# Sorting edges in 128 lanes, with the comparison row in PSUM

**Trace summary.** One profiled execution on the slowest core, in us unless ns is written; L12 is line 12 of the kernel. 1 busy time (PEld: TensorE's weight loads), 2 busy tenths in 40 slices (PEclk: granted clock), 3 DMA queues, 4 the chain that ended last, 5 costly groups with the idle time before them and its releaser, 6 DMA issues.

```text
span 13065.9 us, 340043 instructions
## 1 busy us (share of the span) xinstructions
PE 9068.9 (69%) x126398; PEld 6436.3 (49%) x126399; DVE 9398.4 (72%) x22760; ACT 3242.0 (25%) x7842; POOL 5775.5 (44%) x5063
## 2 busy tenths in 40 slices
PE   2444444440057877787787788888899999999885
PEld 2333333330046766676776777777344444444332
DVE  7555555553776676676667667666999999999996
ACT  0000000001832121221212212221333333333332
POOL 3888888881021121122112112211666666666662
PEclk9999999998588897897788789888555555555555
DMA  4111111113864564474455447454111111111111
GB/s 149 19 19 19 19 19 19 19 18 108 290 213 135 150 180 128 134 203 133 131 166 165 131 141 203 142 150 133 37 34 32 31 31 32 31 32 32 31 30 21
DMA packets 591014, 1212.38 MB, mean 93 GB/s; under 512 B 167006, under 2 KB 225123, under 8 KB 580074
## 3 DMA queue, kind: packets, MB, share of 16 engines
q1 hardware_dynamic: 433752, 1057.68, 25.0%
q0 software_dynamic: 147856, 70.36, 7.3%
q10 hardware_dynamic: 8348, 67.94, 2.2%
HBM read 1051.10 MB, written 140.43 MB: 91 GB/s over the span
## 4 chain that ended last, share of the span: by engine, by line
PE 33%; DVE 22%; issue 17%; DMA 3%; POOL 1%; DVEq 1%; ACT 1%; SPq 0%; POOLq 0%; ACTq 0%
PE psum L1692 9%; PE psum L1724 8%; PE psum L1771 6%; PE psum L1707 6%; DVE space L1265 4%; DVE space L1297 2%; PE psum L1810 2%; DMA space<-src_rows 2%; DVE space L1234 2%; DVE space L1301 2%; DVE space L1306 2%; PE psum L1797 1%; DVE space L1312 1%; DVE space L1261 1%; PE psum L1781 1%
## 5 line engine op out<-in xcount | busy, mean ns | idle before, releaser
L1810 PE MATMUL psum<-w_mix,space 65*128 65x448 f32 x4144 | 3283.2, 973 | 390.4 <-DVE space L1265 316.7
L728 POOL DMA_INDIRECT space<-feature_table,space x2000 | 2429.9, 1215 | 616.0 <-issue 615.7
L651 POOL TENSOR_TENSOR claim_out<-claim_in 128x1 f32<-128x1 f32 x447 | 100.1, 224 | 5837.3 <-DMA table<-space 3006.0
L660 POOL DMA_INDIRECT slots<-space x1600 | 2259.9, 1412 | 463.1 <-issue 463.1
L1810 PEld LDWEIGHTS psum<-w_mix,space 65*128 65x128 f32 x4144 | 1306.1, 330 | 1724.8 <-issue 1355.1
L1445 ACT ACTIVATE space<-psum 128x375 f32<-128x375 f32 x2400 | 948.3, 435 | 3076.0 <-PE psum L1692 3052.1
L1068 DVE TENSOR_TENSOR space<-psum,space 128x320 f32<-128x320 f32 x2400 | 1065.8, 485 | 811.5 <-PE psum L1707 798.1
L1724 PE MATMUL psum<-space 128*128 128x96 bf16 x24000 | 1296.3, 207 | 256.7 <-issue 193.5
L1692 PE MATMUL psum<-space 128*32 128x125 fp8e4 x72000 | 1350.7, 227 | 149.8 <-issue 147.9
L1629 PE MATMUL psum<-space 125*125 125x100 bf16 x1600 | 387.8, 313 | 1474.5 <-DVE space L885 1336.5
L1724 PEld LDWEIGHTS psum<-space 128*128 128x128 fp8e4 x24000 | 1104.3, 97 | 416.1 <-issue 292.2
(11 more groups left out here) (267 smaller groups left out, 12267.9 us busy)
## 6 DMA issues: line engine op xcount, KB each, us to landing
space<-marks SPq DMA_DIRECT2D x2400, 320.0 KB
space<-src_rows SPq DMA_DIRECT2D x102, 640.0 KB, 4.7
marks<-space SPq DMA_DIRECT2D x100, 640.0 KB, 3.2
space<-distances ACTq DMA_DIRECT2D x100, 640.0 KB
space<-block_ids SPq DMA_DIRECT2D x202, 195.3 KB
slots<-space SPq DMA_DIRECT2D x82, 448.0 KB, 6.2
space<-feature_table,space POOLq DMA_INDIRECT x2072, 2.7
slots<-space POOLq DMA_INDIRECT x1640, 2.6
```

The costliest lines, as they stand in the source:

```text
L660: g.indirect_dma_start(out=slots, out_offset=bass.IndirectOffsetOnAxis(ap=stage_row[:, s, c:c + 1], axis=0), in_=stage[:, s, c, :], in_off ...
L728: g.indirect_dma_start(out=gathered_rows[0:SLOTS, half, t, :], out_offset=None, in_=feature_table, in_offset=bass.IndirectOffsetOnAxis(ap= ...
L1810: last = mm(radial[:, t, 0:MIX_S + MIX_V], hidden[:, slot, t * LANES:(t + 1) * LANES], w2_mix[:, :], start=True, stop=True)
```

**Old kernel.**

| What | Value |
|---|---|
| Time, median of 3 runs (lowest to highest) | 13060.87 us (13036.92 to 13063.01) |
| Profiled execution: its time / its span | 13067.59 us / 13065.9 us |
| TensorE busy (matmul) | 9068.9 us, 69% of the span |
| VectorE busy | 9398.4 us, 72% |
| ScalarE busy | 3242.0 us, 25% |
| GpSimd busy | 5775.5 us, 44% |

**Task.**

```python
def _max_cut_grad(x, src, dst, edge_weight, num_nodes):
    msg = x[src] * edge_weight[:, None]
    return jax.ops.segment_sum(msg, dst, num_segments=num_nodes)
...
def lift_step(h, wb):
    W, b = wb
    g = _l2_normalize(_max_cut_grad(h, src, dst, edge_weight, N))
    out = jnp.concatenate([h, g], axis=1) @ W + b
    return (_l2_normalize(out), None)
...
h = jnp.maximum(_layernorm(x, axis=-1), 0.0)
x = x + _L0_gnn_ref(h, edge_index, edge_weight, L0_gnn_lift_W, L0_gnn_lift_b, L0_gnn_proj_W, L0_gnn_proj_b)
h = jnp.maximum(_layernorm(x, axis=-1), 0.0)
x = x + _L1_gnn_ref(h, edge_weight, edge_attr_3, edge_index, L1_gnn_w1, L1_gnn_b1, L1_gnn_w2, L1_gnn_b2)
```

**Change tried.** Edges now lie in 128 lanes of 1568 columns (196 turns). 1562 columns are full; the last 64 edges fill half of one more column, and the rest is padding whose block is -1 and whose row is the trash row. The last 64 edges come in four transfers of their own, which wait until the pads have been written. A scatter writes 128 rows instead of 125. The row of numbers 0 to 99 and the lane number, against which VectorE compares, are copied once into PSUM bank 5 and read from there; the lane comparison, before an operation of a tile with a per-partition scalar, becomes an operation of two tiles.

```diff
--- before.py
+++ after.py
@@ -42,9 +42,11 @@
     assert NODE_LANES * BLOCKS == N and BLOCKS == 100
     BLOCKS_PADDED = -(-BLOCKS // 8) * 8
     ROWS = LANES * BLOCKS_PADDED
-    EDGE_LANES = 125
-    EDGE_COLS = E // EDGE_LANES
-    assert EDGE_LANES * EDGE_COLS == E
+    EDGE_LANES = LANES
+    FULL_COLS = E // EDGE_LANES
+    REST = E - FULL_COLS * EDGE_LANES
+    EDGE_COLS = -(-(FULL_COLS + 1) // 16) * 16
+    assert REST == LANES // 2 and EDGE_COLS - FULL_COLS <= 8
 
 
 
@@ -251,7 +253,8 @@
         carve.at = attr_at + 3 * EDGE_COLS
         empty_recs = carve(FILL, REC)
         prepared_at = carve.at
-        dst_in, src_in, int_a = (carve(EDGE_COLS)[0:EDGE_LANES].bitcast(I32) for _ in range(3))
+        dst_words, src_words, int_words = (carve(EDGE_COLS) for _ in range(3))
+        dst_in, src_in, int_a = (t.bitcast(I32) for t in (dst_words, src_words, int_words))
         weight_in, work_a, work_b = (carve(EDGE_COLS)[0:EDGE_LANES] for _ in range(3))
         dst_lane, weight, src_lane, dst_block = (edge_recs[:, :, k] for k in (0, 1, 2, REC - 2))
         unit = edge_recs[:, :, FRAME - 1:FRAME + 2]
@@ -361,6 +364,8 @@
 
         ids_psum = banks(0, 4)
         same, looked_up = banks(0, 2)[0:EDGE_LANES], banks(2, 2)[0:EDGE_LANES]
+        block_numbers = psum[:, 5 * BANK:5 * BANK + BLOCKS]
+        lane_number = psum[0:BLOCKS, 5 * BANK + BLOCKS:5 * BANK + BLOCKS + 1]
         pair_counts = psum[0:BLOCKS, 4 * BANK:4 * BANK + QUAD_COLS]
         list_ranks = psum[:, 7 * BANK:7 * BANK + TURN]
         list_counts = psum[:, 7 * BANK + TURN:7 * BANK + 2 * TURN]
@@ -379,6 +384,7 @@
 
         edges_loaded = sem("edges_loaded")
         attr_loaded = sem("attr_loaded")
+        pads_ready = sem("pads_ready")
         x_loaded = sem("x_loaded")
         params_loaded = sem("params_loaded")
         cleared = sem("cleared")
@@ -499,10 +505,18 @@
 
         @block.sync
         def _(sp):
-            sp.dma_start(dst_in, dst.rearrange("(p c) -> p c", p=EDGE_LANES)).then_inc(edges_loaded, 16)
-            sp.dma_start(src_in, src.rearrange("(p c) -> p c", p=EDGE_LANES)).then_inc(edges_loaded, 16)
-            sp.dma_start(weight_in, edge_weight.rearrange("(p c) -> p c", p=EDGE_LANES)).then_inc(edges_loaded, 16)
-            sp.dma_start(attr, edge_attr.rearrange("(p c) k -> p c k", p=EDGE_LANES)).then_inc(attr_loaded, 16)
+            full = FULL_COLS * EDGE_LANES
+            for to, edges in ((dst_in, dst), (src_in, src), (weight_in, edge_weight)):
+                sp.dma_start(to[:, 0:FULL_COLS], edges[0:full].rearrange("(p c) -> p c", p=EDGE_LANES)
+                             ).then_inc(edges_loaded, 16)
+            sp.dma_start(attr[:, 0:FULL_COLS, :], edge_attr[0:full, :].rearrange("(p c) k -> p c k", p=EDGE_LANES)
+                         ).then_inc(attr_loaded, 16)
+            sp.wait_ge(pads_ready, 4)
+            for to, edges in ((dst_in, dst), (src_in, src), (weight_in, edge_weight)):
+                sp.dma_start(to[0:REST, FULL_COLS:FULL_COLS + 1], edges[full:E].rearrange("(p c) -> p c", p=REST)
+                             ).then_inc(edges_loaded, 16)
+            sp.dma_start(attr[0:REST, FULL_COLS:FULL_COLS + 1, :], edge_attr[full:E, :].rearrange("(p c) k -> p c k", p=REST)
+                         ).then_inc(attr_loaded, 16)
 
             sp.wait_ge(empty_ready, 6)
             with sp.Fori(0, FILLS, 1) as i:
@@ -754,14 +768,15 @@
         @block.vector
         def _(dve):
             v = nc.vector
+            for t, value in ((dst_words[:, FULL_COLS:EDGE_COLS], 0.0), (src_words[:, FULL_COLS:EDGE_COLS], 0.0),
+                             (weight_in[:, FULL_COLS:EDGE_COLS], 0.0), (attr[:, FULL_COLS:EDGE_COLS, :], 1.0)):
+                v.memset(t, value).then_inc(pads_ready, 1)
             for t in (zeros, xs, weights2):
                 v.memset(t[tuple(slice(None) for _ in t.shape)], 0.0).then_inc(cleared, 1)
             for at, value in ((slice(0, 1), 0.0), (slice(1, 2), -1.0), (slice(2, 3), 0.0), (slice(3, 4), -1.0),
                               (slice(4, BLOCK_AT), 0.0), (slice(BLOCK_AT, REC), -1.0)):
                 v.memset(empty_recs[:, :, at], value).then_inc(empty_ready, 1)
             step = Chain(dve, "sort_steps")
-            step(v.memset(block_f[:, EDGE_COLS:ID_COLS], -1.0))
-            step(v.memset(src_block[:, EDGE_COLS:ID_COLS], -1.0))
             dve.wait_ge(constants_ready, 10)
             v.tensor_copy(before_bf[:, :], before[:, :]).then_inc(bf_ready, 1)
             v.tensor_copy(ones_bf[:, :], ones[:, :]).then_inc(bf_ready, 1)
@@ -790,7 +805,7 @@
             v.engine_nop().then_inc(quad_added, 2)
             v.engine_nop().then_inc(spill_sums_added, 2)
 
-            dve.wait_ge(edges_loaded, 48)
+            dve.wait_ge(edges_loaded, 96)
 
             def split(nodes, lane, blk):
                 step(v.tensor_copy(work_a, nodes))
@@ -806,6 +821,12 @@
 
             dst_blk, src_blk = block_f[:, 0:EDGE_COLS], src_block[:, 0:EDGE_COLS]
             split(dst_in, dst_lane, dst_blk)
+
+            def clear_pads(blocks):
+                step(v.memset(blocks[REST:LANES, FULL_COLS:FULL_COLS + 1], -1.0))
+                step(v.memset(blocks[:, FULL_COLS + 1:ID_COLS], -1.0))
+
+            clear_pads(block_f)
             v.engine_nop().then_inc(blocks_ready, 1)
             split(src_in, src_lane, src_blk)
             step(v.scalar_tensor_tensor(src_row, src_lane, float(BLOCKS_PADDED), src_blk, ALU.mult, ALU.add))
@@ -827,7 +848,11 @@
             step(v.scalar_tensor_tensor(base_row, work_a, float(STEPS * UNIT_TILES - UNIT_TILES), base_row,
                                         ALU.mult, ALU.add))
 
-            dve.wait_ge(attr_loaded, 16)
+            clear_pads(src_block)
+            step(v.tensor_copy(base_row[REST:LANES, FULL_COLS:FULL_COLS + 1], trash_row[REST:LANES, 0:1]))
+            step(v.tensor_copy(base_row[:, FULL_COLS + 1:EDGE_COLS], trash_row[:, 1:EDGE_COLS - FULL_COLS]))
+
+            dve.wait_ge(attr_loaded, 32)
             step(v.tensor_tensor(unit, attr, attr, ALU.mult))
             v.tensor_reduce(work_a, unit, AX, ALU.add).then_inc(lengths_squared, 1)
             dve.wait_ge(lengths_ready, 1)
@@ -861,18 +886,21 @@
 
             def marks_of(out_marks, blocks, at, lanes):
                 return v.tensor_tensor(
-                    out_marks, columns[0:lanes, 0:BLOCKS].rearrange("p (a n) -> p a n", a=1).to_broadcast(
+                    out_marks, block_numbers[0:lanes, :].rearrange("p (a n) -> p a n", a=1).to_broadcast(
                         [lanes, TURN, BLOCKS]),
                     blocks[:, at].rearrange("p (t a) -> p t a", a=1).to_broadcast([lanes, TURN, BLOCKS]), ALU.is_equal)
 
             def mark_turn(slot, turn, loaded):
                 dve.wait_ge(ids_loaded[slot], loaded)
-                v.tensor_scalar(dst_turned[:, slot, :], id_ring[:, slot, :], own_lane[0:BLOCKS, 0:1], None, ALU.is_equal
+                v.tensor_tensor(dst_turned[:, slot, :], id_ring[:, slot, :],
+                                lane_number.to_broadcast([BLOCKS, TURN * EDGE_LANES]), ALU.is_equal
                                 ).then_inc(dst_turned_ready, 1)
                 at = bass.ds(turn * TURN, TURN)
                 marks_of(dst_marks[:, slot, :, :], block_f, at, EDGE_LANES)
                 marks_of(src_marks[:, slot, :, :], src_block, at, EDGE_LANES).then_inc(columns_marked, 1)
 
+            v.tensor_copy(block_numbers, columns[:, 0:BLOCKS])
+            v.tensor_copy(lane_number, own_lane[0:BLOCKS, 0:1])
             v.memset(run_list[:, :], 0.0)
             step(v.engine_nop())
             mark_turn(0, 0, 16)
```

**Forecast.** The prediction took GpSimd to bound the sort loop: 13061 - 765 for the loop + 15 for the preparation = 12311 us, leaned up to 12325 us. It gave 8 chances in 10 for 12260 to 12460 us.

**After the run.**

| | before | after |
|---|---|---|
| Time, median of 4 runs | 13060.39 us (13036.92 to 13063.01) | 12298.23 us (12277.89 to 12319.39) |
| Profiled execution: its time / its span | 13067.59 / 13065.9 us | 12295.93 / 12294.3 us |
| GpSimd busy | 5775.5 us | 5004.3 us |
| VectorE busy | 9398.4 us | 9513.3 us |

A forecast was written before the change was run, and what follows sets the result against it.

The forecast's parts named there:

- GpSimd sets the pace of the sort loop: Sort loop: GpSimd bounds it at 13.8 us per turn before and 10.2 after; VectorE has slack, waiting 4.98 us per turn.
- The long scatter of each turn is GpSimd waiting for VectorE's comparison of two SBUF operands: Sort loop: one scatter per turn takes 2.82 us beside SBUF comparisons, 1.19 otherwise; PSUM operands save 1.8 us per turn.
- A scatter of 128 rows costs less than one of 125: Sort loop scatters: 0.96 us instead of 1.19, taken for an effect of row count; saves 1.8 us per turn.
- 196 turns instead of 200: Sort loop: 196 turns replace 200, one of three things said to shorten GpSimd's work; no separate size given.
- VectorE's round grows to 9.4 us, still under GpSimd's 10.2: Sort loop: lane comparison loses its fast form, 1.2 us instead of 0.47; from about 8.7 us the round becomes 9.4.
- The loop takes 2000 us: Sort loop: 196 turns of 10.2 us make 2000 us, about 765 us less than before.
- The preparation grows by 15 us: Before the sort loop: four small transfers behind the large loads and the clearing of pads add 15 us.
- The strongest rival: Sort loop: broadcast PSUM comparisons run three times slower, VectorE's round about 15.6 us, kernel 13360 us; chance of slower 0.02.
- the 14 us that were added because VectorE was thought near its limit: Whole kernel: the forecast leaned a little longer than its sum, from 12311 to 12325 us, since VectorE is near the limit.
- The rest of the kernel: Outside the sort loop and its preparation: the layers and the last convolution stay as they are.

**Why the prediction was right.**

The kernel went from 13060.39 to 12298.23 us, ratio 0.9421 (0.9409 to 0.9432), because the eight scatters of a turn, which set the pace of the sort loop before and after, became cheaper on GpSimd in two separate ways: the long one no longer waits for VectorE's comparisons, and a scatter of 128 rows is cheaper to issue than one of 125. Their busy time fell from 2259.9 to 1506.9 us, and the loop from 2768 to 2018 us. Four kernels give the shares. The move to PSUM was worth 373 us with 125 lanes (13062.14 to 12688.92 us) and 316 us with 128 (12614.54 to 12298.23 us). The 128 lanes, fewer turns and shorter preparation included, were worth 448 us with the numbers in SBUF (13062.14 to 12614.54 us) and 391 us with them in PSUM (12688.92 to 12298.23 us).

1. **GpSimd sets the pace of the sort loop: right.** Before, VectorE waited 4.98 us in a turn for scatters to land; after, 1.6 us on average (318.4 us over 196 turns).
2. **The long scatter of each turn is GpSimd waiting for VectorE's comparison of two SBUF operands: right.** With only the compared numbers moved to PSUM the old kernel took 12688.92 us, and its scatters fell from a mean of 1412 to 1188 ns, 1.79 us per turn against the 1.8 forecast. With the numbers back in SBUF in the new kernel it took 12614.54 us, and nearly every scatter that met comparisons ended 0.82 to 0.85 us after them instead of 0.96 us after its own start. The Trainium skill states the rule (SBUF — State Buffer, section "Who interferes with whom"): a VectorE instruction with two SBUF inputs contends with a GpSimd instruction that reads SBUF, as its second input comes through the shared read interface. The traces agree: the same one-hots at the same 982 ns cost 1.58 to 1.79 us of GpSimd per turn with both inputs in SBUF and nothing that shows with one in PSUM. The forecast spoke of two SBUF tiles only; the lane comparison in its fast form, a tile and a per-partition scalar in SBUF, holds a scatter too, which cost 15 us in the whole loop.
3. **A scatter of 128 rows costs less than one of 125: right in size, incomplete in reason.** The mean went from 1188 ns (125 rows, numbers in PSUM) to 961 ns, which is 0.227 x 1568 = 356 us; the forecast of 1.8 us per turn gives 353. But it isn't the full 128 rows that are cheap. In two kernels whose scatters wrote 15 different counts, the time went by the largest divisor k of the count that is at most 16: 127 rows (k = 1) took 2.54 us, 122 (k = 2) 1.66, 124 (k = 4) 1.31, 125 (k = 5) 1.20, 120 (k = 15) 0.99 and 128 (k = 16) 0.96 to 1.00. The Trainium skill has this choice (DMA: Bandwidth & Descriptors, section "Why a DMA increments its semaphore by 16 and not by 1"): a transfer is split over the largest k up to 16 that divides both sides' slowest dimension. The runs agree with the choice, and show that with a small k the issue on GpSimd is long too.
4. **196 turns instead of 200: right.** The 32 scatters that went at 1188 ns are 38 us of busy time, and with their gaps 4 rounds of 12.05 us, or 48 us (12.05 is 2409.7 us over 200 turns with PSUM alone).
5. **VectorE's round grows to 9.4 us, still under GpSimd's 10.2: right in what follows, too high.** The lane comparison takes 1210 ns, as forecast (1.2 us), and the base, given as 8.7 us, is 13.8 - 4.98 = 8.8. But the new round is about 8.6 us, 10.2 less the 1.6 of waiting. The forecast left out that VectorE also waited for TensorE's looked-up counts. These are the groups that wait for them: the kernel before, the old kernel with only the numbers in PSUM, and the changed kernel with only the lane comparison back in its fast form:

```profile
L893 DVE TENSOR_TENSOR space<-psum,space 125x400 f32<-125x400 f32 x400 | 228.0, 570 | 202.4 <-PE psum L1631 202.4
L899 DVE TENSOR_TENSOR space<-psum,space 125x400 f32<-125x400 f32 x400 | 227.9, 570 | 60.9 <-PE psum L1637 60.9
L920 DVE TENSOR_TENSOR space<-psum,space 128x400 f32<-128x400 f32 x392 | 223.0, 569 | 103.5 <-PE psum L1658 103.5
```

The wait was 1.01 us per turn before, 0.30 with the longer comparison in 125 lanes, 0.53 with the fast one in 128 lanes, and nothing with both changes (0.7 us in the whole loop). So the longer comparison fills 0.5 to 0.7 us of it, and the 128 lanes take away the other part. With them the weight loads of this look-up on TensorE fell from a mean of 218 ns (125x125) to 135 ns (128x128); no run changed these alone.
6. **The loop takes 2000 us: 2017.7.** The steady round is the forecast 10.20 us (claims at 2158.55 and 2168.75); a few gaps between scatters of up to 1.6 us make up most of the rest: all gaps are 466.2 us where 196 x (7 x 0.30 + 0.16) = 443 were counted.
7. **The preparation grows by 15 us: wrong.** GpSimd's first claim came 9.7 us earlier, at 171.5 us. VectorE began on the edges at 16.47 instead of 22.57 us, although the wait now covers six loads instead of three and lies behind the large attribute load. Its later wait for the first block numbers fell from 9.2 to 6.3 us. The gain goes with the lanes: the preparation took 181.2 us with 125 lanes and the numbers in PSUM, and 170.5 us with 128 lanes and the numbers in SBUF. The loads of 128 lanes fill the DMA engines, those of 125 don't.

The DMA traffic of the first 60 us in 40 slices of 1.5 us, the kernel before:

```profile
DMA  0233374388767833274328843259999999999999
GB/s 0 64 115 137 128 288 187 137 340 331 279 240 304 329 151 141 128 311 178 130 128 336 314 160 128 110 240 409 401 406 406 409 404 409 404 406 411 401 413 399
```

and the changed kernel:

```profile
DMA  0699999995999999999999999999999999999999
GB/s 0 154 408 400 404 508 400 412 325 195 381 416 421 418 421 418 421 416 407 416 421 418 421 413 416 421 416 421 418 421 418 418 416 416 413 421 418 421 416 416
```

With 125 lanes the third to fifth slices run at 115 to 137 GB/s and a third of the engines' time, with 128 lanes at about 400. Five engines of 16, by the rule of point 3, would be 5/16 x 400 = 125 GB/s (worked out from these rows). Here the prediction took the extra small loads for a cost and overlooked that the same row count rules the large ones.

The strongest rival, comparisons with a broadcast PSUM operand at a third of their pace, did not come about: 982 ns before and after. (Its price, by the forecast's own figures, is 12311 + 196 x 5.4 = 13369 us, where 13360 was given.) That the time came out 27 us from the forecast is in part luck. The two wrong terms (18 us more in the loop than 2000, 25 us less before it) largely cancel, and the 14 us that were added because VectorE was thought near its limit were not needed: it waited 1.6 us in a turn. The rest of the kernel was taken as unchanged; the 11 us by which it is shorter are less than the spread between runs of one kernel (12277.89 to 12319.39 us).

**What to carry to other kernels.**

When GpSimd sets the pace with indirect DMAs, look at what VectorE does beside its long ones: move one operand of a two-tile VectorE operation to PSUM, even if the operation gets no faster or loses a fast form. Give indirect scatters and plain loads alike a row count with a large divisor up to 16 (128, 120 or 112, not 125 or 127); here that paid for the padding. And sum by rounds: the VectorE instruction that grew by 0.74 us cost nothing, as it filled waits.

**What the runs showed of the hardware.**

- The cost of issuing a scatter on GpSimd isn't monotonic in its rows: 113 rows take 2.35 us and 128 take 0.96 to 1.00. Where the divisor is 16 the count matters little: 112 rows take 0.93 us and 64 take 0.90.
- The stall by VectorE is the rest of VectorE's instruction, not a slowdown: a scatter ended 0.84 us after two long comparisons of SBUF operands and 0.83 us after a short one in its fast form (0.48 us, its tile and its per-partition scalar both in SBUF). That form cost 15 us over the whole loop.
- TensorE's clock didn't matter in the loop. With only the lane comparison back in its fast form the granted clock of this stage was 0.52 (the 1.2 GHz level for nearly all of it) where the changed kernel had 1.00. TensorE's matmuls were busy there for 1086.2 us against 1086.4, and the loop took 2032.9 us against 2017.7; the 15 us between them are those of the scatters. With all numbers back in SBUF the clock was 0.52 too, and the loop's 309 us more are again those of the scatters (310). What made the clock fall was not tried.
